# Attention maxima as 64 by 64 matmuls with one pair of banks, and exponentials of 1024 columns

## The diff under test

A maxima step takes two pairs of heads and one quarter of the keys, instead of one pair and one half of the keys. Each of its four matmuls uses the rows of one head alone and writes 64 partitions. Only one pair of banks is left for the maxima, so a step waits for the reduction before it. Each step has a place of its own: place 0 of a slot is between the scores and the values product, place 1 is at the slot's end. Two pairs of banks hold the scores, ScalarE takes the exponentials of a tile in one instruction of 1024 columns, and the waits go by whole tiles. The new `reduces` on VectorE follows the same places. The rearranged rows in `m_rows` put the maxima in the order of the queries, and `split_m` reduces four partial maxima in place of two.

```diff
-        mx2 = sb("mx2", [P, 2, NPAIR], F32)
+        mx2 = sb("mx2", [P, 4, NPAIR], F32)
...
-        score = [psb(f"score{i}") for i in range(2)]
-        maxps = [ctx.enter_context(nc.psum_tensor(f"maxps{i}", [P, 2, 512], F32)) for i in range(2)]
+        score = [ctx.enter_context(nc.psum_tensor(f"score{i}", [P, 2, 512], F32)) for i in range(2)]
+        maxps = ctx.enter_context(nc.psum_tensor("maxps", [P, 2, 512], F32))
...
-        MAX_STEPS = {0: [4], 1: [5], 2: [6], 3: [7], 4: [8], 5: [9], 6: [10, 11], 7: [12], 8: [13, 14], 9: [15]}
-        EARLY_STEPS = {10: [0], 11: [1], 12: [2, 3]}
+        MAX_STEPS = {(0, 1): 4, (1, 0): 5, (2, 0): 6, (2, 1): 7, (3, 1): 8, (4, 1): 9, (5, 0): 10, (6, 0): 11,
+                     (6, 1): 12, (7, 1): 13, (8, 1): 14, (9, 0): 15}
+        EARLY_STEPS = {(10, 1): 0, (11, 0): 1, (12, 0): 2, (12, 1): 3}
...
-                        for h in range(2 if known != -1 else 0):
-                            act.wait_ge(score_ready, i * (2 * KT) + (2 * t + h + 1))
+                        if known != -1:
+                            act.wait_ge(score_ready, i * (2 * KT) + (2 * t + 2))
                             if not (known == 0 and t < 2):
                                 act.wait_ge(pv_done, i * KT + (t - 1))
-                            nc.scalar.activation(probs[(t + p) % 2][0:n, h * 512:h * 512 + 512], score[h][0:n, :],
-                                                 ACT.Exp).then_inc(exp_done, 1)
+                            nc.scalar.activation(probs[(t + p) % 2][0:n, :],
+                                                 score[(t + p) % 2][0:n, :, :].rearrange("k a c -> k (a c)"),
+                                                 ACT.Exp).then_inc(exp_done, 2)
...
-                nc.vector.tensor_reduce(mx2[:, s // 8, s % 8:s % 8 + 1], maxps[s % 2][:, :, 0:MCH[2 * (s // 8)][1]],
-                                        AX.XY, ALU.max).then_inc(max_red, 1)
+                chunk, quad = s // 4, s % 4
+                nc.vector.tensor_reduce(mx2[:, chunk, 2 * quad:2 * quad + 2], maxps[:, :, 0:MCH[chunk][1]],
+                                        AX.X, ALU.max).then_inc(max_red, 1)
...
-                nc.vector.tensor_tensor(mx[:, :], mx2[:, 0, :], mx2[:, 1, :], ALU.max).then_inc(m_chain, 1)
+                nc.vector.tensor_reduce(mx[:, :], mx2[:, :, :].rearrange("p c n -> p n c"), AX.X, ALU.max)\
+                    .then_inc(m_chain, 1)
...
             def max_step(b, s, p, known, kb):
-                pair, half = s % 8, s // 8
+                chunk, quad = s // 4, s % 4
...
-                if not (known == 0 and s < 2):
-                    pe.wait_ge(max_red, b * 16 + (s - 1))
-                for c in range(2):
-                    lo, w = MCH[2 * half + c]
-                    last = nc.tensor.matmul(maxps[s % 2][:, c, 0:w], qmax[p][0:ROWS, pair * P:(pair + 1) * P],
-                                            kst[kb][0:ROWS, pair, lo:lo + w], start=True, stop=True)
+                if not (known == 0 and s < 1):
+                    pe.wait_ge(max_red, b * 16 + s)
+                pe.sem_inc(max_begun, 1)
+                lo, w = MCH[chunk]
+                for a in range(2):
+                    r0, r1 = ((0, BASE[0] + AROWS), (BASE[1], ROWS))[a]
+                    for side in range(2):
+                        pair = 2 * quad + side
+                        last = nc.tensor.matmul(maxps[64 * side:64 * side + 64, a, 0:w],
+                                                qmax[p][r0:r1, pair * P + 64 * a:pair * P + 64 * a + 64],
+                                                kst[kb][r0:r1, pair, lo:lo + w], start=True, stop=True)
                 last.then_inc(max_ready, 1)
...
+                rows = misc[0:MROWS, :].rearrange("m (u s a n) -> m u a s n", u=2, s=2, a=2)
                 for j in range(4):
-                    last = nc.tensor.matmul(misc[0:MROWS, j * P:(j + 1) * P], mparts[:, 4 * h + j, :],
+                    last = nc.tensor.matmul(rows[:, j // 2, j % 2, :, :], mparts[:, 4 * h + j, :],
                                             ident_b[:, :], start=True, stop=True)
...
+            def scores(i, t, p, known, kb, ahead=1):
                 n = keys_of(t)
-                for h in range(2):
...
+                if t == 0:
+                    pe.wait_ge(qsc_in, i * 32 + 32)
+                    pe.wait_ge(mrow_evac, i * 2 + 2)
+                if not (known == 0 and t <= ahead):
+                    pe.wait_ge(exp_done, i * (2 * KT) + 2 * (t - ahead))
+                for pair in range(NPAIR):
+                    last = nc.tensor.matmul(score[(t + p) % 2][0:n, pair // 4, (pair % 4) * P:(pair % 4 + 1) * P],
+                                            kst[kb][0:ROWS, pair, t * P:t * P + n],
+                                            qsc[p][0:ROWS, pair * P:(pair + 1) * P], start=True, stop=True)
+                last.then_inc(score_ready, 2)
...
+                pe.wait_ge(exp_done, i * (2 * KT) + (2 * t + 2))
                 for pair in range(NPAIR):
                     g, r = pair % 4, pair // 4
-                    if pair % 4 == 0:
-                        pe.wait_ge(exp_done, i * (2 * KT) + (2 * t + r + 1))
...
+                def maxima(i, t, place, p, known, kb):
+
+                    if (t, place) in MAX_STEPS and (known is None or known + 1 < NB):
+                        max_step(i + 1, MAX_STEPS[t, place], 1 - p, None, (kb + 1) % NKST)
+                    if (t, place) in EARLY_STEPS and (known is None or known + 2 < NB):
+                        max_step(i + 2, EARLY_STEPS[t, place], p, None, (kb + 2) % NKST)
+
                 def body(i, r, p, known, kb):
                     for t in range(KT):
                         if known != -1:
                             scores(i, t, p, known, kb)
+                        maxima(i, t, 0, p, known, kb)
                         if t > 0 and known != -1:
                             p_v(i, t - 1, p, known)
...
-                        if known is None or known + 1 < NB:
-                            for s in MAX_STEPS.get(t, ()):
-                                max_step(i + 1, s, 1 - p, None, (kb + 1) % NKST)
-                        if known is None or known + 2 < NB:
-                            for s in EARLY_STEPS.get(t, ()):
-                                max_step(i + 2, s, p, None, (kb + 2) % NKST)
+                        maxima(i, t, 1, p, known, kb)
```

More of the change, by code:

```diff
@@ L263, in cross_attention @@
             "mask": kst_flat[NKST - 1][:, :].bitcast(U16), "xn": probs2, "xnT": args2, "qf": att,
-            "q_scr": q_scr, "ps_t": [maxps[0][:, i, :] for i in range(2)], "ps_q": [maxps[1][:, i, :] for i in range(2)],
-            "ps_f": score[0]})
+            "q_scr": q_scr, "ps_t": [maxps[:, i, :] for i in range(2)], "ps_q": [score[1][:, i, :] for i in range(2)],
+            "ps_f": score[0][:, 0, :]})
         w_in = sem("w_in1")
@@ L274, in cross_attention @@
         qmax_in, qsc_in = sem("qmax_in"), sem("qsc_in")
-        max_ready, max_red, m_chain, m_parts = sem("max_ready"), sem("max_red"), sem("m_chain"), sem("m_parts")
+        max_begun, max_ready, max_red, m_chain, m_parts = sem("max_begun"), sem("max_ready"), sem("max_red"), sem("m_chain"), sem("m_parts")
         mrow_done, mrow_evac = sem("mrow_done"), sem("mrow_evac")
@@ L421, in body @@
                         load_ctx(b, 0)
+                        sp.wait_ge(score_ready, b * (2 * KT))
+                        load_q(b, 0)
                     for a in range(2):
@@ L428, in body @@
                     sp.dma_start(mask_k[0:KLAST, KT - 1, :], maskT_d[b, (KT - 1) * P:SK, :]).then_inc(mask_kin, 16)
-                    if known != 0:
-                        sp.wait_ge(score_ready, b * (2 * KT))
-                        load_q(b, 0)
                     sp.wait_ge(qmax_in, b * 96 + 96)
@@ L625, in vector_program, with reduces @@
             with dve.If(query.all_true(dve)):
-                for s in sum(EARLY_STEPS.values(), []):
+                for s in EARLY_STEPS.values():
                     reduce_step(0, s)
+                def reduces(i, t, place, known):
+                    if (t, place) in MAX_STEPS and (known is None or known + 1 < NB):
+                        reduce_step(i + 1, MAX_STEPS[t, place])
+                    if (t, place) in EARLY_STEPS and (known is None or known + 2 < NB):
+                        reduce_step(i + 2, EARLY_STEPS[t, place])
                 def body(i, r, p, known, kb):
@@ L634, in body @@
                             split_m(i + 1, 0 if known == -1 else None)
+                        reduces(i, t, 0, known)
                         if t in MISC and wanted(*MISC[t][0:2], known):
@@ L643, in body @@
                                 norm_o(i - 1, r if p == 1 else r - 1, 1 - p)
-                        if known is None or known + 1 < NB:
-                            for s in MAX_STEPS.get(t, ()):
-                                reduce_step(i + 1, s)
```

(34 more changed lines are left out.)

## The program it belongs to

```python
def _L0_xattn_ref(query, key, value, mask, Wq, bq, Wk, bk, Wv, bv, Wo, bo):
    q = _split_heads(query @ Wq.T + bq)            # 32 batches, 16 heads, 64 queries, 8
    k = _split_heads(key @ Wk.T + bk)              # 32 batches, 16 heads, 1601 keys, 8
    v = _split_heads(value @ Wv.T + bv)
    scores = jnp.einsum('bhqd,bhkd->bhqk', q, k) / math.sqrt(DH)
    scores = jnp.where(mask[:, None, :, :], scores, jnp.float32(1e-09))
    attn = jax.nn.softmax(scores, axis=-1)
    x = jnp.einsum('bhqk,bhkd->bhqd', attn, v)
    ...
    return x @ Wo.T + bo
x = x + _L0_xattn_ref(_layernorm(x, axis=-1), ctx_1024, ctx_1024, mask_BxSxS2_bf1, ...)
x = x + _L0_attn_ref(_layernorm(x, axis=-1), ...)
x = x + _L0_ffn_ref(_layernorm(x, axis=-1), ...)
```

## The kernel as it stood

| | before |
|---|---|
| time, median of 3 runs | 1368.78 us (1363.25 to 1369.74) |
| the profiled execution's own time | 1374.71 us |
| its span in the profile | 1372.9 us |
| TensorE matmul busy | 1213.3 us (88%) |
| VectorE busy | 809.6 us (59%) |
| ScalarE busy | 730.7 us (53%) |
| GpSimd busy | 443.5 us (32%) |
| mean granted TensorE clock | 0.944 of full speed |

### Profiler output for the unedited kernel

One profiled execution on the slowest core, in us unless ns is written; L12 is line 12 of the kernel. 1 busy time (PEld: TensorE's weight loads), 2 busy tenths in 40 slices (PEclk: granted clock), 3 DMA queues, 4 the chain that ended last, 5 costly groups with the idle time before them and its releaser, 6 DMA issues. The chain is left out here.

```text
span 1372.9 us, 38201 instructions
## 1 busy us (share of the span) xinstructions
PE 1213.3 (88%) x14090; PEld 851.7 (62%) x14090; DVE 809.6 (59%) x1437; ACT 730.7 (53%) x1343; POOL 443.5 (32%) x499
## 2 busy tenths in 40 slices
PE   4475998999999999999999999999987579999997
PEld 2143666666666666666666666666665366777775
DVE  8563665666666766667666666666727974111115
ACT  2342665666666666666666666666664213333332
POOL 4440333433444334443334433333317521000001
PEclk7697999999999999999999999999998678999999
DMA  5686877787877878778888778887500000000000
GB/s 197 127 208 155 159 145 155 159 169 173 169 157 166 174 178 166 152 158 169 183 160 166 162 152 165 181 164 162 117 26 10 0 1 1 23 24 16 15 16 31
DMA packets 132698, 168.53 MB, mean 123 GB/s; under 512 B 39456, under 2 KB 123296, under 8 KB 132512
## 3 DMA queue, kind: packets, MB, share of 16 engines
q1 hardware_dynamic: 132640, 167.77, 57.8%
HBM read 117.88 MB, written 43.54 MB: 118 GB/s over the span
## 5 line engine op out<-in xcount | busy, mean ns | idle before, releaser
L562 DVE TENSOR_REDUCE mx<-maxps 128x1 f32<-128x802 f32 (+1 forms) x512 | 497.4, 988 | 214.5 <-PE maxps L725 208.2
L526 ACT ACTIVATE probs<-score 128x512 f32<-128x512 f32 (+1 forms) x832 | 451.1, 596 | 260.1 <-PE score L747 256.8
L725 PE MATMUL maxps<-kst,qmax 112*128 112x401 bf16 (+1 forms) x1024 | 253.5, 341 | 78.6 <-DMA kst<-k_scr 55.8
L448 POOL TENSOR_TENSOR krest<-kf,kparts 128x400 f32<-128x400 f32 (+1 forms) x128 | 119.9, 936 | 577.6 <-ACT kparts L502 577.4
L765 PE MATMUL pvps<-probs,v 128*32 128x128 f32 x6656 | 271.4, 281 | 0.1
L747 PEld LDWEIGHTS score<-qsc,kst 112*128 112x128 bf16 (+1 forms) x3328 | 223.4, 100 | 69.7 <-issue 4.1
L747 PE MATMUL score<-qsc,kst 112*128 112x128 bf16 (+1 forms) x3328 | 263.1, 221 | 0.8 <-ACT qsc L508 0.4
L725 PEld LDWEIGHTS maxps<-kst,qmax 112*128 112x128 bf16 x1024 | 87.6, 99 | 176.7 <-issue 113.0
L765 PEld LDWEIGHTS pvps<-probs,v 128*32 128x32 f32 x6656 | 158.0, 110 | 44.2 <-issue 2.1
L1298 ACT ACTIVATE hT<-ps_up 128x512 f32<-128x512 f32 x128 | 76.0, 597 | 139.2 <-PE ps_up L1413 139.1
L1364 DVE SCALAR_TENSOR_TENSOR acc<-ps_dn,swe,acc 128x128 f32<-128x128 f32 x128 | 36.0, 344 | 171.9 <-PE ps_dn L1402 154.3
(11 more groups left out here) (160 smaller groups left out, 739.2 us busy)
## 6 DMA issues: line engine op xcount, KB each, us to landing
kst<-k_scr SPq DMA_DIRECT2D x192, 200.2 KB, 5.6
kst<-k_scr SPq DMA_DIRECT2D x192, 200.0 KB, 5.1
ctxT<-in_ctxT SPq DMA_DIRECT2D x32, 800.5 KB, 7.6
k_scr<-kparts SPq DMA_DIRECT2D x64, 300.4 KB, 7.9
k_scr<-kparts SPq DMA_DIRECT2D x64, 300.0 KB, 3.7
qsc<-qmax SPq DMA_DIRECT2D x64, 96.0 KB, 6.1
kst<-in_mask SPq DMA_DIRECT2D x1, 3202.0 KB, 14.0
qmax<-q_scr SPq DMA_DIRECT2D x192, 16.0 KB, 3.6
```

The costliest lines, as they stand in the source:

```text
L448: nc.gpsimd.tensor_tensor(krest[j % 2][:, 0:w], kf[j % 2][:, 0:w], kparts[:, HI, lo:hi], ALU.subtract)\
L526: nc.scalar.activation(probs[(t + p) % 2][0:n, h * 512:h * 512 + 512], score[h][0:n, :], ACT.Exp).then_inc(exp_done, 1)
L562: nc.vector.tensor_reduce(mx2[:, s // 8, s % 8:s % 8 + 1], maxps[s % 2][:, :, 0:MCH[2 * (s // 8)][1]], AX.XY, ALU.max).then_inc(max_red, 1)
L725: last = nc.tensor.matmul(maxps[s % 2][:, c, 0:w], qmax[p][0:ROWS, pair * P:(pair + 1) * P], kst[kb][0:ROWS, pair, lo:lo + w], start=True, ...
```

## A guess before measuring

TensorE was taken to set the pace in the cross-attention. Per batch, 3.6 us of stalls less 0.4 and 1.7 us gave +1.5 us, about +50 us in all: 1420 us, range 1345 to 1470.

## Timing with the edit

New time over old: 1.1565, so slower.

The changed kernel took 1581.16 us (median of 4 runs, 1574.20 to 1584.04) against 1366.18 us of the kernel before (also the median of 4, 1363.25 to 1369.74): a ratio of 1.1565, with a 95% interval of 1.1513 to 1.1617. That is 215 us more, where 50 were forecast, and outside the range of 1345 to 1470 us.

The account below looks back on a forecast made before the run.

Parts of the forecast that it names:

- the frame of the sum: Cross-attention on TensorE, per batch: stalls 3.6 us, less 0.4 us of shorter steps and 1.7 us of hidden load wait.
- waits for want of a second pair of banks: Maxima steps on TensorE: each must wait for the reduction before it, a 1.47 us cycle; 3.6 us lost per batch.
- the three behind a score group: Steps following (0,1), (4,1) and (8,1), with only a score group between: 0.6 us lost each time.
- the one behind the small operations of the split: Step after (10,1): dependent small operations of 0.4 us each hold the reduction back, about 1.1 us lost.
- the one behind a value copy: Step after (7,1): a value copy of 0.69 us holds the reduction back, 0.5 us lost.
- the last: Step after (12,0): 0.2 us lost waiting for the reduction.
- The wait for key tiles: TensorE's wait for the key load, 1.7 us per batch, would be hidden by the reduction stalls.
- The steps were to shrink from 0.35 to 0.31 us: Maxima steps on TensorE: 0.04 us saved at each of ten steps that need not wait, 0.4 us per batch.
- a price of 0.14 us for changing the tiling: Maxima steps on TensorE: entering and leaving another tiling should cost some 0.14 us, included in the 0.31 us step.
- the net of +50 us: Whole kernel: stalls less both savings give +1.5 us per batch, about +50 us; slower had chance 0.68.
- Four quadrants do run at once: Maxima matmuls on TensorE: if four 64 by 64 quadrants run at once, the columns streamed per step halve.
- The exponentials of 1024 columns: ScalarE's longer exponentials were to stay hidden; no cost was put on them.

## Afterwards

### Why the prediction was wrong

**The main cause was not in it.** The changed kernel is 215 us slower mainly because TensorE's loop over two batches no longer stays in the engine's instruction memory and is fetched anew at each of its twelve jumps back. Writing the loop out, so that the program never jumps back, took 111 us from the changed kernel (1581 to 1470 us). The other way round, 64 bare semaphore increments ahead of the loop of the kernel before, which push its end over one more block of code, made that kernel 150 us slower (1373 to 1523 us; 9 us of it the increments themselves), and 256 of them, a whole block, gave all back but the time of the increments (1409 us). The trace says the same in packets: 145 on the instruction queue with the change, 35 before, and 110 more is what twelve fetches of 9 blocks and a slightly longer program come to.

**The step that failed** is the frame of the sum: it counted what the engine does with each instruction, and put at nothing what the instructions themselves cost to fetch. The change adds 32 matmuls per batch, each with a weight load, and 16 increments; less some waits, this lengthens the loop over two batches from 1684 to 1813 instructions, and the loop stays in the engine only while it is short enough and lies well. By the loop written out this was worth about 111 us or more; the sum had no term for it.

**How the loops lie.** The Trainium skill, "Runtime: NRT & Kernel Launch", section on instruction fetch mechanics, gives TensorE an instruction memory of 2048 instructions, filled in blocks of 256, and says that a jump to code outside a window of two such blocks has to wait for a DMA. The packets here agree with the block (16.4 KB each). They do not agree with a window of two: a loop of 1684 instructions jumps back without a gap, and here the measurement decides. The gap in the middle of a maxima step, in the trace of the changed kernel, falls on instruction 1190 of its loop; counted back in blocks of 256, that puts the loop's first instruction 90 into a block, and the loop's 1813 instructions end in the eighth block. The loop of before begins at the same place to within an instruction, by the counts of the two programs, and its 1684 end at about 1774, some 18 short of the end of the seventh. The kernel before was thus some 18 instructions from this cost; 64 later its loop ends at about 1838, in the eighth block too, and 256 later in the seventh of its own again. In these runs a loop over seven blocks stays and one over eight does not; that one more block is fetched ahead (nine packets for each jump) is an inference from the count. Of the changed loop's instructions 32 increment a semaphore on which no engine waits. Without them it would be 1781 instructions, which seven blocks hold if it begins at most 11 into one; this was not run.

**What a jump costs.** A pass of the loop over two batches is 16.4 us longer. From 314.41 to 1050.12 us, ten passes, gaps without a releaser make 5.7 us of it (4.9 at the jump, 0.8 further on). The lower clock makes about as much, by two estimates. A mean of 0.92 of full speed from 400 to 800 us, with half speed as the other level, means 16% of the stretch at half, some 32 us lost in 5.4 passes, or 5.9 us in each. Matmuls keep TensorE busy for 60.4 us of a pass there, and for 55.8 us with the loop written out and the clock at 1.00, which gives 4.6 us. The remaining 5 to 6 us per pass, 2.4 to 3 us per batch, are what the forecast was about; it had 1.5 us.

**The forecast of waits for want of a second pair of banks was right, place by place; its net sum was too small.** It said that a step must wait for the reduction before it wherever too little work lies between them, at six of the sixteen steps, 3.6 us per batch in all. From 300 to 1050 us of the trace exactly these six steps wait for a reduction: the three behind a score group 0.4, 0.6 and 0.6 us (0.6 each was forecast), the one behind the small operations of the split 0.9 (1.1), the one behind a value copy 0.5 (0.5), the last 0.4 (0.2). Over the whole run it is 118.7 / 32 = 3.7 us per batch. The wait for key tiles was to vanish, worth 1.7 us per batch; it fell by (55.8 - 17.2) / 32 = 1.2.

The steps were to shrink from 0.35 to 0.31 us, at a price of 0.14 us for changing the tiling that no row had shown. They shrank to 0.29, but a key projection ahead of one now takes 0.87 us from start to start (500.96 to 501.83 us of the trace) where it took 0.78, so that next to nothing was saved: for two batches the matmuls keep TensorE busy for 55.8 us with the loop written out, and for 55.2 us in the kernel before. Whether the 0.09 us are the change of tiling or the increment ahead of each step was not separated.

Against the net of +50 us stand 63 us between the two kernels with loops written out (1470 and 1407 us), 67 us between the changed kernel and the one before with 64 increments, both of which fetch their loops anew (1581 us, and 1523 less the 9 us of the increments), and 98 us between the changed kernel written out and the kernel before as it was (1470 and 1373 us). The one pair of banks is not all of this either: with the quadrants and two pairs of banks, loop written out, the wait for reductions was 3.3 us in all, and yet the kernel took 1436 us, 28 more than the kernel before written out, with 63.0 us of waits for key tiles.

**Four quadrants do run at once.** Four matmuls of 401 columns take 0.29 us from start to start where two over the whole array took 0.35, and in the trace of the changed kernel the four together last 0.36 us, where one that a gap cut off from the other three lasts 0.35. The Trainium skill, "TensorEngine Tiling (Array Packing)", section on tiling modes, says that tiles work in parallel and that a change of tiling drains the array; the trace agrees with the first, and the 0.29 us, more than half of 0.35, and the 0.87 us in place of 0.78 leave room for the second, which no run isolates. The exponentials of 1024 columns stayed hidden, as forecast: TensorE waited for one for 0.7 us in all.

### What to carry to other kernels

Before changing what stands in a long loop, count the instructions of the busiest engine in it, and look at the instruction queue's packets in the profile: more of them than the program is long means that code is being fetched again. Gaps that nothing releases, ahead of the first instruction of a loop or in the middle of a step that waits for nothing, are its sign in the timeline. Smaller matmuls that run at once save time in the array but add instructions, and a comparison of two kernels whose loops lie on two sides of such a limit says little about the edit itself.

### What the runs showed of the hardware

- A loop of 1684 instructions on TensorE ran without gaps or cost some 12 us a pass more, depending only on how many instructions stand ahead of it: 1373, 1523 and (with 256) 1409 us.
- The gap itself was 4 to 5 us; the half-speed clock behind it cost about as much again (mean granted clock 0.91 and 0.92 from 400 to 800 us, against 1.00).
- A bare semaphore increment on TensorE took 0.15 us (256 in 38.6 us).
- A program written out was not faster than a loop that stays: the kernel before lost 35 us (1407 against 1373 us), with 108 packets on the instruction queue, 18 us more idle time ahead of the maxima and a mean clock of 0.95 from 400 to 800 us.
